# Two of the six transfers that stack Q are begun by ScalarE instead of SyncE, in a four-layer cross-attention kernel

## The chip, the cores and the metric

The kernel runs on one core of a Trainium2 chip. The time is device microseconds of one execution; lower is better. The kernel before takes 7005.38 us, the median of three runs (7003.78 to 7006.66).

## The reference

Four cross-attention layers run one after the other on 32 sequences of 256 positions by 256 features. Layer 0 has 16 heads of 64; layers 1, 2 and 3 have 16 heads of 16. Layer 3 holds a self-attention and a cross-attention. What matters here are the projections of the small-head layers and their scores:

```
def _L2_xattn_ref(query, key_value, W_qkv, b_qkv, W_o, b_o, ln_gamma, ln_beta):
    ...
            Q = (query @ Wq.T + bq).reshape(B, Sq, N_HEADS, D_K).transpose(0, 2, 1, 3)
            K = (key_value @ Wk.T + bk).reshape(B, Skv, N_HEADS, D_K).transpose(0, 2, 1, 3)
            V = (key_value @ Wv.T + bv).reshape(B, Skv, N_HEADS, D_K).transpose(0, 2, 1, 3)
            scores = jnp.einsum('bhqd,bhkd->bhqk', Q.astype(jnp.float32), K.astype(jnp.float32))
            scores = scores / np.sqrt(D_K)
            attn = jax.nn.softmax(scores, axis=-1)
            ...
            output = context @ W_o.T + b_o
    ...
    x = _L0_xattn_ref(x, ctx_1024, ctx_1024, mask_BxSxS2_bf0, ...)
    x = _L1_xattn_ref(ctx_1024, ctx_1024, x, mask_Bx1x1xS2_if1, ...)
    x = _L2_xattn_ref(x, ctx_1024, ...)
    x = _L3_xattn_ref(x, ctx_1024, mask_1x1xSxS_bk0, ...)
```

## The kernel before

The 32 sequences are worked through two at a time, as streams 0 and 1 (`s`). One turn of the main loop holds one pair's layers 1 to 3 and, interleaved with them, layer 0 of the next pair. Fifteen turns run in a loop (`BODY`), with a short start (`FIRST`, layer 0 alone) and a last turn written apart (`LAST`). The order of the steps is a string of digits written out by hand (`ORDER`); every engine walks the same list and executes its own part of each step, so each engine's order is fixed and the engines wait for each other through semaphores.

The attentions with heads of 16 are called L1, L2, SA and CA. In each, step `Q` (and likewise `K`) is done so:

- TensorE projects into a PSUM buffer `misc`.
- ScalarE writes the result, rounded, as the high part (`Q_HI`, a quarter of `inner[s]`), two ACTIVATEs (L987 in L1, L990 otherwise), and raises `kq_hi[s]`.
- VectorE writes the rest as the low part (`Q_LO`, L1102 or L1105), once `kq_hi[s]` is up, and frees the PSUM buffer.
- SyncE stacks the parts into `q_st[s]` (for K: `k_wide[s]`) by six DMA transfers (L584; L569 for K). Each reads 128 partitions of 256 numbers and writes 16 partitions of 2048 numbers, 128 KB. Partition `64 * j + 16 * term` is where it begins: `j` is the half of the heads, and terms 0 and 2 are the high part of Q, term 1 the low part. In L1 two more small transfers for each tensor write penalty rows (L577, L560).

Step `X` then makes the scores (L796) from `q_st` and `k_wide` and VectorE takes their largest (L1111); step `MT` brings these maxima back into a row of `q_st` (L1006 on ScalarE, L590 on SyncE), and step `E` makes the scores again (L773), which ScalarE exponentiates (L942, or L939 in L1). Layer 0 has its own steps: `K0` and `Q0` (L979 on ScalarE, L1092 on VectorE), `P0` (exponentials L951, then shares L1133 and L1137 on VectorE), `TP` (transposes L819, copies L958 on ScalarE and L1145 on VectorE), `PV0` (L744), `C0` (L965). Step `T` writes a layer's context (L1013 on ScalarE in L2, SA and CA), which the output projection (L683) reads.

SyncE issues all DMA transfers of the kernel before, in one queue. It waits for the last reader of the scores, then for `kq_hi`, and ahead of the low part for VectorE.

Of the kernel before, what the change touches and what calls it, by code (L numbers as in the profile page):

```python
# [7 lines left out]
F32 = mybir.dt.float32  # L8
# [225 lines left out]
def build(nc, t):  # L234

    with ExitStack() as ctx:
# [68 lines left out]
        q_st = [sb(f"q_st{s}", [P, PAIRS, S], F32R) for s in two]  # L305
# [22 lines left out]
        Q_HI, Q_LO, K_HI, K_LO = range(4)  # L328
# [40 lines left out]
        kq_hi = each("kq_hi", lambda seg, s: count(seg, s, "K", "Q"))  # L369
# [49 lines left out]
        def wait_scores_read(eng, w, s, a):  # L419

            e = last_unit(w, s, a)
            eng.wait_ge(wide_free[e % 2].sem, wide_free[e % 2].at(w, e // 2 + 1))
# [63 lines left out]
        def settle(eng):  # L486


            eng.sem_inc(settled, 1)
# [5 lines left out]
        def _(sp):  # L495
# [13 lines left out]
            for s in two:  # L509
                for j in range(2):  # L510
                    at = 64 * j + MAX_ROW
# [19 lines left out]
            def steps(w):  # L531
                for st in w.seg.steps:
# [13 lines left out]
                    elif st.kind in ("W6", "W1"):  # L546
                        for x in two:
                            wait_used(sp, w, w.seg.last_use["F2", x, a, 0])
                            settle(sp)
                        to_f, to_g = ("w5f", "w5g") if st.kind == "W6" else ("w1f", "w1g")  # L550
                        sp.dma_start(wf[:, :, :], t[to_f]).then_inc(ff_dma.sem, 16)
                        sp.dma_start(wg[:, :, :], t[to_g]).then_inc(ff_dma.sem, 16)
                    elif st.kind == "K":
                        wait_scores_read(sp, w, s, a)
                        settle(sp)
                        if a == L1:
                            sp.wait_ge(pen1_ready[s].sem, pen1_ready[s].at(w, 2))
                            for j in range(2):
                                at = 64 * j + PENALTY_ROW
                                sp.dma_start(k_wide[s][at:at + 1, :, :].bitcast(F32),  # L560
                                             pen1_row[s].bitcast(F32).unsqueeze(1).to_broadcast([1, PAIRS, S])
                                             ).then_inc(k_dma[s].sem, 16)
                        sp.wait_ge(kq_hi[s].sem, kq_hi[s].at(w, w.seg.kq_no["K", s, a] + 1))
                        for term, part in ((0, K_HI), (1, K_HI), (2, K_LO)):
                            if part == K_LO:
                                wait_result(sp, w, "K", s, a)
                            for j in range(2):
                                at = 64 * j + 16 * term
                                sp.dma_start(k_wide[s][at:at + 16, :, :].bitcast(F32), split(s, part)[:, j, :].bitcast(F32)  # L569
                                             ).then_inc(k_dma[s].sem, 16)  # L570
                    elif st.kind == "Q":
                        wait_scores_read(sp, w, s, a)
                        settle(sp)
                        if a == L1:
                            for j in range(2):
                                at = 64 * j + PENALTY_ROW
                                sp.dma_start(q_st[s][at:at + 1, :, :].bitcast(F32), ones).then_inc(q_dma[s].sem, 16)  # L577
                        sp.wait_ge(kq_hi[s].sem, kq_hi[s].at(w, w.seg.kq_no["Q", s, a] + 1))
                        for term, part in ((0, Q_HI), (2, Q_HI), (1, Q_LO)):
                            if part == Q_LO:  # L580
                                wait_result(sp, w, "Q", s, a)
                            for j in range(2):
                                at = 64 * j + 16 * term
                                sp.dma_start(q_st[s][at:at + 16, :, :].bitcast(F32), split(s, part)[:, j, :].bitcast(F32)  # L584
                                             ).then_inc(q_dma[s].sem, 16)
                    elif st.kind == "MT":
                        wait_result(sp, w, "MT", s, a)
                        for j in range(2):
                            at = 64 * j + PENALTY_ROW
                            sp.dma_start(q_st[s][at:at + 2, :, :].bitcast(F32),  # L590
                                         neg_max_t[s][H * j:H * j + H, :].bitcast(F32)).then_inc(m_dma[s].sem, 16)
                    elif st.kind == "OUT":
                        b = w.i * STREAMS + ((w.turn - 1) * STREAMS + s)
                        sp.wait_ge(out_ready[s].sem, out_ready[s].at(w, 1))
                        settle(sp)
                        sp.dma_start(t["out"][bass.ds(b, 1)].rearrange("b (k p) s -> p (b k) s", p=P), y_t[s][:, :, :]
                                     ).then_inc(out_dma[s].sem, 16)
# [323 lines left out]
        def _(act):  # L921
# [6 lines left out]
            def steps(w):  # L928
                for st in w.seg.steps:
# [52 lines left out]
                    elif kind in ("K", "Q"):  # L982
                        wait_misc_full(act, w, u)
                        part = split(s, K_HI if kind == "K" else Q_HI)
                        for m in range(KT):
                            if a == L1:
                                ins = nc.scalar.activation(part[:, m, :], misc[b][:, m, :], ACT.Identity)  # L987
                            else:
                                name = {L2: "b2", SA: "b3", CA: "b4"}[a] + kind.lower()
                                ins = fn(part[:, m, :], misc[b][:, m, :], ACT.Identity, bias=col(name, m))  # L990
                        ins.then_inc(kq_hi[s].sem, 1)
                    elif kind == "V0":
                        wait_v0_read(act, w, s, a)
                        for tt in range(QT):
                            b = (u + tt) % BANKS
                            wait_misc_full(act, w, u + tt)
                            nc.scalar.copy(v0[:, tt, :, :], flat(b).rearrange("p (h c) -> p h c", h=H0)
                                           ).then_inc(misc_free[b].sem, 1)
                    elif kind == "V":
                        wait_v_read(act, w, s, a)  # L1000
                        wait_misc_full(act, w, u)
                        nc.scalar.copy(v_heads(s)[:, :, :, 0:16], misc[b][:, :, :].rearrange("p t (h c) -> p t h c", h=H)
                                       ).then_inc(misc_free[b].sem, 1)
                    elif kind == "MT":
                        wait_misc_full(act, w, u)
                        nc.scalar.copy(neg_max_t[s], misc[b][0:2 * H, 0, :]).then_inc(misc_free[b].sem, 1)  # L1006
                    elif kind == "T":
                        wait_misc_full(act, w, u)
                        for m in range(KT):
                            if a == L1:  # L1010
                                ins = nc.scalar.activation(inner[s][:, m, :], misc[b][:, m, :], ACT.Identity)
                            else:
                                ins = fn(inner[s][:, m, :], misc[b][:, m, :], ACT.Identity,  # L1013
                                         bias=col({L2: "b2v", SA: "b3v", CA: "b4v"}[a], m))
                        ins.then_inc(misc_free[b].sem, 1)
                    elif kind == "LNb":
                        wait_misc_full(act, w, u)
                        dst = y_t[s] if a == 3 else x_t[s]
                        for m in range(KT):
                            ins = fn(dst[:, m, :], misc[b][:, m, :], ACT.Identity, bias=col(f"be{a}", m),  # L1020
                                     scale=col(f"g{a}", m))
                        ins.then_inc(misc_free[b].sem, 1)
                    elif kind == "F1" and n % 2 == 0:
                        wait_misc_full(act, w, u)
                        if a == 1 and n == 2:
                            wait_k_stacked(act, w, s, L2)
                        for half_ in range(2):
                            m = 2 * n + half_
                            ins = fn(inner[s][:, m, :], misc[b][:, half_, :], ACT.Relu,
                                     bias=col("b1f" if a == 1 else "b5f", m))  # L1030
                        ins.then_inc(misc_free[b].sem, 1)
# [249 lines left out]
```

## Time and profile before

| what | value |
|---|---|
| median of three runs | 7005.38 us (7003.78 to 7006.66) |
| the profiled execution's own time | 7004.05 us |
| its span, first to last instruction | 7002.2 us |
| TensorE busy | 6258.2 us, 89% of the span |
| VectorE busy | 3478.7 us, 50% |
| ScalarE busy | 2969.7 us, 42% |
| mean granted TensorE clock | 0.974 of full |
| DMA | 325.17 MB, mean 46 GB/s |

TensorE is the engine to watch: where it is idle, time is lost, and idle time of the others costs nothing by itself. The profiled execution takes 1.3 us less than the median of the runs. One turn lasts some 427 us (the same wide matmul row comes back at 442.15, 869.35 and 1296.03 us in the chain of work that ended last).

### The profile page before, as it was taken

The page shows a single profiled execution, that of the slowest core. Times are in us where ns is not written, and L with a number is a line of the kernel's source. Part 1 is how long each engine was busy: PE and PEld are TensorE (multiplying, and loading weights), DVE is VectorE, ACT ScalarE, POOL GpSimd, SP SyncE. Part 2 cuts the span into 40 slices and gives each one's busy share as a digit, 9 for nine tenths or more (in the row PEclk, how much of TensorE's full clock was granted, in tenths as well). Part 3 has the DMA queues.
Part 4 walks back from the last instruction along what each step waited for, and adds up shares of the span by engine and source line. Part 5 has one row for each costly group of instructions (what it writes and reads, how often), then busy time and mean ns, then how long its engine had stood idle before and what let it go on. Part 6 is the DMA issues. An engine that isn't in the chain of part 4 may idle for free.

```text
span 7002.2 us, 113691 instructions
## 1 busy us (share of the span) xinstructions
PE 6258.2 (89%) x41758; PEld 4107.9 (59%) x41758; DVE 3478.7 (50%) x7306; ACT 2969.7 (42%) x6465; POOL 215.8 (3%) x464
## 2 busy tenths in 40 slices
PE   5798998989989899898989989899898998989978
PEld 3555656556655566556556565565655656556555
DVE  3455554545555454554545545555454554545444
ACT  2343543444434344443444434354344443444433
POOL 0000000000000000000000000000000000000000
PEclk9899999999999999999999999999999999999989
DMA  1223223322233221332222232322332223322233
GB/s 65 39 48 52 39 34 55 53 46 44 30 70 41 46 48 38 53 41 46 49 48 46 38 55 48 51 40 33 55 53 46 44 30 70 41 46 48 41 46 40
DMA packets 292265, 325.17 MB, mean 46 GB/s; under 512 B 43312, under 2 KB 282736, under 8 KB 283504
## 3 DMA queue, kind: packets, MB, share of 16 engines
q1 hardware_dynamic: 291696, 317.53, 27.8%
q8 instruction: 364, 5.96, 0.4%
q14 instruction: 205, 1.68, 0.1%
HBM read 102.42 MB, written 8.39 MB: 16 GB/s over the span
## 4 chain that ended last, share of the span: by engine, by line
PE 64%; DVE 10%; ACT 7%; issue 7%; DMA 4%; SPq 3%; POOL 1%; DVEq 0%; ACTq 0%; POOLq 0%
PE misc L683 28%; PE acc L709 6%; DVE neg_max L1111 5%; PE wide L773 4%; PE wide L796 3%; PE acc L744 3%; PE misc L842 3%; PE misc L691 3%; PE wide L728 2%; ACT probs L951 2%; PE misc L819 2%; DMA q_st<-inner 2%; PE misc L868 2%; SPq L584 2%; PE misc L878 2%
## 5 line engine op out<-in xcount | busy, mean ns | idle before, releaser
L1111 DVE TENSOR_REDUCE neg_max<-wide 128x4 f32<-128x1024 f32 x1024 | 1217.3, 1221 | 465.4 <-PE wide L796 461.1
L942 ACT ACTIVATE probs<-wide 128x1024 f32<-128x1024 f32 x768 | 784.9, 1027 | 407.0 <-PE wide L773 318.8
L796 PE MATMUL wide<-k_wide,q_st 63*128 63x256 f32 x4096 | 495.4, 335 | 210.8 <-DMA k_wide<-inner 115.5
L709 PE MATMUL acc<-probs,v 128*32 128x256 f32 x8192 | 616.3, 391 | 32.1 <-ACT probs L942 25.1
L796 PEld LDWEIGHTS wide<-k_wide,q_st 63*128 63x128 f32 x4096 | 314.5, 196 | 535.3 <-issue 354.8
L951 ACT ACTIVATE probs<-wide,top 128x256 f32<-128x256 f32 x1024 | 470.8, 476 | 218.9 <-DVE top L1127 204.2
L773 PE MATMUL wide<-q_st,k_wide 64*128 64x256 f32 x4096 | 494.6, 327 | 41.5 <-ACT probs L942 13.3
L773 PEld LDWEIGHTS wide<-q_st,k_wide 64*128 64x128 f32 x4096 | 302.8, 186 | 364.6 <-issue 259.0
L683 PE MATMUL misc<-x_t,wf 128*128 128x256 f32 x2048 | 474.8, 384 | 2.6
L1127 DVE TENSOR_REDUCE top<-wide 128x2 f32<-128x512 f32 x512 | 329.4, 685 | 284.5 <-PE wide L728 284.5
L803 PE MATMUL misc<-pen,ident_b 128*128 128x512 bf16 x1560 | 437.1, 395 | 37.6 <-issue 29.2
L683 PE MATMUL misc<-inner,wg 128*128 128x256 f32 x2048 | 455.7, 381 | 1.2 <-issue 1.0
L683 PEld LDWEIGHTS misc<-x_t,wf 128*128 128x128 f32 x2048 | 379.0, 190 | 79.7 <-issue 20.3
L683 PEld LDWEIGHTS misc<-inner,wg 128*128 128x128 f32 x2048 | 384.1, 190 | 55.6 <-issue 1.8
L1179 DVE TENSOR_SCALAR rows<-misc,mean_var,small 128x256 f32<-128x256 f32 x448 | 223.1, 540 | 278.6 <-POOL small L635 278.6
L744 PE MATMUL acc<-probs_t,v 128*64 128x256 f32 x2048 | 283.7, 398 | 71.9 <-DVE probs_t L1145 64.0
L819 PE MATMUL misc<-ident,probs 128*128 128x128 f32 x2048 | 282.8, 280 | 72.6 <-DVE probs L1137 61.1
L1020 ACT ACTIVATE x_t<-misc,cols 128x256 f32<-128x256 f32 x384 | 196.2, 565 | 347.7 <-PE misc L691 347.7
L709 PEld LDWEIGHTS acc<-probs,v 128*32 128x32 f32 x8192 | 180.6, 109 | 237.6 <-ACT probs L942 73.9
L1118 DVE RECIPROCAL small<-misc 128x8 f32<-128x8 f32 x512 | 104.1, 203 | 421.1 <-PE misc L878 419.3
L939 ACT ACTIVATE probs<-wide,small 128x1024 f32<-128x1024 f32 x256 | 281.7, 1116 | 67.6 <-PE wide L773 54.8
L819 PEld LDWEIGHTS misc<-ident,probs 128*128 128x128 f32 x2048 | 230.2, 142 | 136.4 <-issue 88.1
(120 smaller groups left out, 9010.8 us busy)
## 6 DMA issues: line engine op xcount, KB each, us to landing
q_st<-inner SPq DMA_DIRECT2D x768, 128.0 KB
k_wide<-inner SPq DMA_DIRECT2D x768, 128.0 KB
wf<-in_w1f SPq DMA_DIRECT2D x16, 1024.0 KB, 4.8
wg<-in_w1g SPq DMA_DIRECT2D x16, 1024.0 KB, 7.4
wf<-in_w5f SPq DMA_DIRECT2D x16, 1024.0 KB, 4.8
wg<-in_w5g SPq DMA_DIRECT2D x16, 1024.0 KB, 6.9
c_t<-in_ctx_t SPq DMA_DIRECT2D x32, 256.0 KB, 2.9
x_t<-in_x_t SPq DMA_DIRECT2D x32, 256.0 KB, 3.4
```

Of the source, the lines that this page charges most:

```text
L683: ins = mm(misc[b][:, half_, :], w[:, k, m * P:m * P + P], x[:, k, :], start=k == 0, stop=k == n - 1)
L709: ins = mm(acc[r:r + SLOT, 0:S], v16[s][:, kt, h:h + SLOT], probs[d][:, j, pp, :], start=kt == 0, stop=kt == QT - 1, skip_group_check=True)
L744: ins = mm(acc[64 * j:64 * j + 64, 0:S], v0[:, kt, 2 * n + j, :], probs_t[z % 2][:, j, kt, :], start=kt == 0, stop=kt == QT - 1, skip_grou ...
L773: ins = mm(wide[d][:, j, pp, :], k_wide[s][rr, p, keys], q_st[s][rr, p, :], start=a != SA and pp == 0, stop=True, skip_group_check=True)
L796: ins = mm(wide[d][:, j, qt, :], q_st[s][rr, n, qt * P:qt * P + P], k_wide[s][rr, n, :], start=a != SA and qt == 0, stop=True, skip_group_ ...
L803: mm(flat(b), ident_b[:, :], pen3[:, :, :], start=True, stop=True)
L819: ins = turn(misc[b][:, kt, qt * P:qt * P + P], probs[d][:, j, qt, kt * P:kt * P + P], ident[:, :])
L939: ins = fn(probs[d][:, :, :, :], wide[d][:, :, :, :], ACT.Exp, bias=pen1_col[s][:, kt:kt + 1], scale=SCALE[a])
L942: ins = fn(probs[d][:, :, :, :], wide[d][:, :, :, :], ACT.Exp, scale=SCALE[a])
L951: ins = fn(probs[d][:, j, qt, :], wide[d][:, j, qt, :], ACT.Exp, bias=top[z % 2][:, j, qt:qt + 1], accum_out=total[z % 2][:, j, qt:qt + 1])
L1111: v.tensor_reduce(neg_max[s][:, :, PAIRS + n::H].rearrange("p t j -> p j t"), wide[d][:, :, :, :], AX_X, ALU.max, negate=True).then_inc(wi ...
L1127: v.tensor_reduce(top[z % 2][:, j, :], wide[d][:, j, :, :], AX_X, ALU.max, negate=True).then_inc(top_ready[z % 2].sem, 1)
```

## The change

ScalarE begins the two transfers of the high part with `j` = 1 (terms 0 and 2) on its own DMA queue, directly behind the two ACTIVATEs that write the high part. It waits first for the last reader of the scores of the attention before, and for its own `kq_hi`. SyncE keeps the two of the high part with `j` = 0 and the two of the low part. The same six transfers, of the same size, are made.

```
                         for term, part in ((0, Q_HI), (2, Q_HI), (1, Q_LO)):
                             if part == Q_LO:
                                 wait_result(sp, w, "Q", s, a)
-                            for j in range(2):
+                            for j in ((0, 1) if part == Q_LO else (0,)):
                                 at = 64 * j + 16 * term
                                 sp.dma_start(q_st[s][at:at + 16, :, :].bitcast(F32), split(s, part)[:, j, :].bitcast(F32)
                                              ).then_inc(q_dma[s].sem, 16)
...
                         ins.then_inc(kq_hi[s].sem, 1)
+                        if kind == "Q":
+                            wait_scores_read(act, w, s, a)
+                            settle(act)
+                            act.wait_ge(kq_hi[s].sem, kq_hi[s].at(w, w.seg.kq_no["Q", s, a] + 1))
+                            for term in (0, 2):
+                                at = 64 + 16 * term
+                                nc.scalar.dma_start(q_st[s][at:at + 16, :, :].bitcast(F32),
+                                                    part[:, 1, :].bitcast(F32)).then_inc(q_dma[s].sem, 16)
```

Added lines move ScalarE's later line numbers by 8: L1013 before is L1021 after.

On ScalarE, in the loop's turn where the Q of SA is written for stream 0, before:

```order
261 L462 REGISTER_ALU
262 L990 ACTIVATE inner<-misc,cols 128x256 x2
263 L1013 ACTIVATE inner<-misc,cols 128x256 x2
264 L462 REGISTER_ALU
265 L990 ACTIVATE inner<-misc,cols 128x256 x2
```

and of the changed kernel:

```order
267 L462 REGISTER_ALU
268 L990 ACTIVATE inner<-misc,cols 128x256 x2
269 L995 REGISTER_ALU
270 L998 DMA q_st<-inner 16x8x256 x2
271 L1021 ACTIVATE inner<-misc,cols 128x256 x2
272 L462 REGISTER_ALU
273 L990 ACTIVATE inner<-misc,cols 128x256 x2
```

The two transfers now stand between the write of Q's high part and the write of the context that the output projection of the other stream reads.

On SyncE, where Q and then K of L1 are stacked for stream 0, before:

```order
51 L584 DMA q_st<-inner 16x8x256 [waits kq_hi_0]
52 L584 DMA q_st<-inner 16x8x256 x3
53 L476 REGISTER_ALU
54 L584 DMA q_st<-inner 16x8x256 [waits misc_free_2]
55 L584 DMA q_st<-inner 16x8x256
56 L557 REGISTER_ALU [waits wide_free_0]
57 L560 DMA k_wide<-row_tile 1x8x256 [waits pen1_ready_0]
```

and of the changed kernel:

```order
51 L584 DMA q_st<-inner 16x8x256 [waits kq_hi_0]
52 L584 DMA q_st<-inner 16x8x256
53 L476 REGISTER_ALU
54 L584 DMA q_st<-inner 16x8x256 [waits misc_free_2]
55 L584 DMA q_st<-inner 16x8x256
56 L557 REGISTER_ALU [waits wide_free_0]
57 L560 DMA k_wide<-row_tile 1x8x256 [waits pen1_ready_0]
```

Two transfers fewer stand ahead of K's on SyncE's queue; the waits stay. TensorE's order is the same in both kernels.

## Rows read from the trace of the kernel before

**Rows 1.** The page: the span, and busy time of each engine

```profile
span 7002.2 us, 113691 instructions
PE 6258.2 (89%) x41758; PEld 4107.9 (59%) x41758; DVE 3478.7 (50%) x7306; ACT 2969.7 (42%) x6465; POOL 215.8 (3%) x464
```

**Rows 2.** Waits, whole span: us in total, times, longest

```profile
PE wide L796 <- DMA k_wide<-inner: 115.5, 15, 7.9
...
DVE mean_var L1175 <- DVE stats L1170: 28.4, 185, 0.2
```

**Rows 3.** Line L584, SyncE's issue of Q's transfers: ns min/median/max

```profile
L584 SPq DMA_DIRECT2D q_st<-inner x768: 547/602/1494, 239.7 to 6925.1; - x192
```

**Rows 4.** Timeline, L1 in one turn: start, us, engine, instruction, [idle before <- releaser]

```profile
1520.44 4.02 SPq L584 DMA_DIRECT2D q_st<-inner  x6
...
1522.78 0.66 ACT L987 ACTIVATE inner<-misc 128x256 fp32r<-128x256 f32 x2 [2.37 <-PE misc L852]
...
1526.24 3.89 SPq L569 DMA_DIRECT2D k_wide<-inner  x6
...
1536.02 1.22 PE L796 MATMUL wide<-k_wide,q_st 63*128 63x256 f32 x8 [7.71 <-DMA k_wide<-inner]
...
1548.67 0.51 PE L796 MATMUL wide<-k_wide,q_st 63*128 63x256 f32 x4 [0.40 <-DMA q_st<-inner]
...
1549.54 0.36 ACT L1006 CAST row_tile<-misc 32x256 fp32r<-32x256 f32 x1 [9.60 <-PE misc L873]
```

**Rows 5.** Windows of 1 us there: span, busy per engine, PEclk, DMA share, GB/s

```profile
1522.00:1523.00 1.00, 1.00 (x6) 0.51 (x4) 0.25 (x2) 0.22 (x1) 0.45 (x2) 1.00 0.79 206
1524.00:1525.00 1.00, 0.43 (x4) 0.43 (x5) 0.94 (x5) 0.00 (x0) 0.00 (x0) 1.00 1.18 124
...
1534.00:1535.00 1.00, 0.00 (x0) 0.00 (x0) 0.00 (x0) 0.00 (x0) 0.00 (x0) 0.50 1.17 121
...
1548.00:1549.00 1.00, 0.60 (x6) 0.30 (x4) 0.46 (x1) 0.00 (x0) 0.00 (x0) 1.00 1.09 291
```

**Rows 6.** Timeline, Q of L2, stream 0

```profile
1624.45 0.48 ACT L951 ACTIVATE probs<-wide,top 128x256 f32<-128x256 f32 x1
...
1627.04 0.84 ACT L979 ACTIVATE k<-misc,cols 128x256 fp32r<-128x256 f32 x2 [0.66 <-PE misc L683]
...
1627.28 0.17 DVE L1133 RECIPROCAL share<-total 128x4 f32<-128x4 f32 x1
...
1629.54 0.65 PE L819 MATMUL misc<-ident,probs 128*128 128x128 f32 x4 [0.44 <-DVE k L1092]
```

**Rows 7.** Timeline, Q of L2, stream 1

```profile
1665.61 0.58 ACT L958 COPY probs_t<-misc 128x512 f32<-128x512 f32 x1
1665.74 3.83 SPq L584 DMA_DIRECT2D q_st<-inner  x6
...
1667.36 1.08 PE L744 MATMUL acc<-probs_t,v 128*64 128x256 f32 x8 [0.30 <-DVE probs_t L1145]
```

**Rows 8.** Timeline, Q of SA, stream 0

```profile
1723.13 0.84 ACT L1013 ACTIVATE inner<-misc,cols 128x256 f32<-128x256 f32 x2
...
1724.37 1.89 PE L683 MATMUL misc<-inner,w2o 128*128 128x256 f32 x8
```

**Rows 9.** Timeline, ScalarE's next work behind Q of SA (stream 1) and CA (both)

```profile
1759.88 0.59 ACT L1002 COPY v<-misc 128x512 f32<-128x512 f32 x1 [0.89 <-PE misc L868]
...
1801.65 1.02 ACT L942 ACTIVATE probs<-wide 128x1024 f32<-128x1024 f32 x1 [0.71 <-PE wide L773]
...
1809.70 0.50 PE L796 MATMUL wide<-k_wide,q_st 63*128 63x256 f32 x4 [0.31 <-DMA q_st<-inner]
...
1833.32 1.02 ACT L942 ACTIVATE probs<-wide 128x1024 f32<-128x1024 f32 x1 [0.52 <-PE wide L773]
...
1834.24 0.58 ACT L958 COPY probs_t<-misc 128x512 f32<-128x512 f32 x1
...
1835.16 1.08 PE L744 MATMUL acc<-probs_t,v 128*64 128x256 f32 x8 [0.43 <-DVE probs_t L1145]
```

## The prediction

> **What bounds the kernel now.** Start with the page's busy times: TensorE is busy for 89% of the span, VectorE for 50%, ScalarE for 42% [rows 1]. So TensorE sets the time, and a stall of ScalarE counts only where TensorE then waits for it. Next come the waits. The longest single one of TensorE on a transfer is at the first scores of L1, for `k_wide`: 115.5 us in the 15 turns of the loop, up to 7.9 us each [rows 2]. The timeline of one turn shows why [rows 4]: SyncE begins Q's six transfers at 1520.44, K's six at 1526.24 to 1530.13, and TensorE starts only at 1536.02, after 7.71 us of idleness. The last issue is over for 5.9 us by then, so issuing is not what it waits for. The windows say what is: from 1524 on the DMA engines are full (share 1.17 to 1.18) and move 121 to 124 GB/s [rows 5]. 128 KB at 124 GB/s is 1.06 us, and issuing one takes 0.64 us (3.83 us for six, median 0.60 each) [rows 3, 7]. At this place the transfers themselves are the limit.
>
> **What the change takes from the DMA side.** The bytes stay. If the two queues only share a fixed 124 GB/s, K lands when it did. But 124 GB/s is not all that the engines can do: the same windows show 206 GB/s in the first microsecond of the burst, before the backlog, and 291 GB/s at 1548, when loads that spread over 128 partitions run beside the last stacking transfers [rows 5]. Each stacking transfer writes only 16 partitions; on one queue they go one after the other, so all engines press on the same 16. With two queues, a transfer into the lower half of `q_st` (`j` = 0, SyncE) and one into the upper half (`j` = 1, ScalarE) can run side by side. If they do fully, the two moved transfers cost nothing and K lands 2 x 1.06 = 2.1 us earlier. Bounds: 0 and 2.1 us a turn. I take 2.1, because a rate that changes from 124 to 291 with the shape of the target points to the target, not to the engines.
>
> The Trainium skill has this as a rule (SBUF — State Buffer, "Door 1: The DMA port swizzle"): the rate follows how many of 16 ports the partitions reach, and 16 consecutive ones reach four, at 27.2 GB/s each, 109 GB/s as an estimate from that page; the trace's 124 GB/s is near it. [...] Against the change speaks the same skill's DMA: Bandwidth & Descriptors, "Issuing engines are not separate DMA queues": initiating on several engines saves only sequencer time; by that sentence the sum would take 0 here.
>
> At the L1 stage of stream 1 TensorE waits 0.40 us for `q_st` [rows 4]; an earlier landing takes that: 0.4 us. In CA, stream 0, it waits 0.31 us for `q_st` [rows 9]; that is netted below. Other layers' scores do not wait for Q, so an earlier landing gives nothing there.
>
> **What it adds on ScalarE.** ScalarE's stream is in order. After each Q it waits for its own write, begins two transfers, and only then goes on. No row shows ScalarE issuing a transfer. The nearest: VectorE waiting for its own result, 28.4 us / 185 = 0.15 us [rows 2]; SyncE's issue, 0.64 us each [rows 7]. So 0.15 + 1.28, and I add some 0.07 for the next instruction to get going: 1.5 us a stage. Below, 0.2 us (the wait alone, if issuing is handed off and does not hold the engine); above, 2.8 us (0.15 + 4 x 0.64 + 0.1, if SyncE's and ScalarE's issues take turns). The nearest row is SyncE's own issue, so 1.5.
>
> Behind ScalarE's two transfers stands whatever comes next in its order. The eight Q stages of a turn, one by one:
>
> - L1, both streams: the next work comes 2.37 us later (stream 0) and 9.60 us later (stream 1) [rows 4]. Cover is larger than 1.5: 0.
> - L2, stream 0: the four exponentials L951 follow at once (1624.45); they end 0.66 us before 1627.04, at 1626.38, and VectorE takes the shares at 1627.28, so 0.9 us are slack. The shares move by 0.6, the low part of `k` behind them on VectorE too, and TensorE waits for exactly that at 1629.54 [rows 6]: +0.6.
> - L2, stream 1: the copy L958 (1665.61, 0.58 us) follows at once. Q's write ends near 1665.72, so it would run from 1667.2 to 1667.8; TensorE's L744 starts at 1667.36 now and would at about 1667.9 [rows 7]: +0.55.
> - SA, stream 0: the context write L1013 (1723.13, ends 1723.97) follows at once; TensorE's projection from it starts at 1724.37 without waiting [rows 8]. Now the write ends at 1723.25 + 1.5 + 0.84 = 1725.6, and TensorE starts at 1725.65: +1.3.
> - SA, stream 1: Q's write ends at 1758.99; L1002 (0.59 us) moves from 1759.88 to 1760.5 [rows 9] and pushes the next exponentials by 0.15: +0.15.
> - CA, stream 0: L942 has 0.71 us of idle time before it [rows 9]; the copy of the context sums behind it comes late and TensorE by about 0.4, of which the 0.31 us of waiting for `q_st` 8 us later swallows most: +0.1.
> - CA, stream 1: L942 has 0.52 us before it; it ends at 1835.3, L958 (0.58) at 1835.85, and TensorE's L744, now at 1835.16 [rows 9], starts at 1835.95: +0.8.
>
> Sum: 0.6 + 0.55 + 1.3 + 0.15 + 0.1 + 0.8 = 3.5 us a turn. Once late, TensorE stays late: its work is a fixed order with an idle share of 11% in all [rows 1], and most of its waits hang on work that TensorE itself feeds.
>
> **The sum.** Per turn -2.1 - 0.4 + 3.5 = +1.0 us; 15 turns and the last one, which has the same eight stages in another order: 16 x 1.0 = +16 us. The profiled execution takes 7004.05 us (span 7002.2 [rows 1]), which is 1.3 us under the median, less than this sum can tell: 7004 + 16 = **7020 us**.
>
> **Rivals.**
>
> - *No overlap of the halves.* The DMA side gives 0 for K and 0.1 of the 0.4; cost 3.5 stays, with 0.3 more in CA: about +3.1 to +3.6 a turn, +50 to +58, 7054 to 7062. For it: the share is already above 1 in the backlog [rows 5], as of engines that are full. Against it: 206 and 291 GB/s in the same view.
> - *Issues take turns.* ScalarE is held for 2.8 us: every stage with cover under 2.8 loses 1.3 more, six stages, +7.8; total +8.8 a turn, +141, 7145. No row shows two issuers; for it speaks only that some issues take 1494 ns against a median of 602 [rows 3]. The Trainium skill (Perfetto Trace Analysis, "DMA Instruction — HWDGE") says the descriptor generator is locked for exclusive use; if both engines lock one, this is what it gives.
> - *Faster: the transfers overlap and the stalls are swallowed.* The one mechanism is ScalarE's hold: cost and gain are equal where it is about 1.1 us (the 3.5 us at 1.5 fall by some 2.6 us per us of hold at first, as the covers of 0.9 and 0.5 us come to suffice). If issuing on ScalarE holds it 0.2 us, the stages cost about 0.1 in all, and a turn saves 2.4: -38, 6966. At a hold of 0.9, or if half of TensorE's lateness is swallowed by its later waits, it is -0.7 a turn: -12, 6992.
> - *Nothing changes.* Gain and loss within 14 us of each other: between the cases.
>
> **How the numbers follow.** A measurement of this kernel can tell about 0.2%, 14 us. Chances: the sum as it stands, +16 with 0 to +32 around it, 0.38; no overlap, 0.22; turns, 0.09; swallowed in part, -12 to 0, 0.18; short hold, 0.13. Slower: nearly all of the second and third and over half of the first, 0.54; same: the rest of the first and most of the fourth, 0.27; faster: the short hold and some of the fourth, 0.19. The range leaves out the case of turns and the end of the short hold: 6975 to 7062. The likeliest case alone: 7004 to 7036.
>
> **What would show it.** In the timeline of the changed kernel: ScalarE's queue with two issues of 0.6 us behind each Q; the wait before L796 in L1 at 5.6 us instead of 7.71, with windows above 150 GB/s in the first 2 us of the burst; TensorE idle for 1.2 us before the projection from the context in SA, stream 0, where it does not wait now; waits of 0.6 to 0.9 us before L819 of L2 and L744. The prediction is wrong if ScalarE's issues take 0.1 or 1.2 us, if the L1 wait stays at 7.7 us, or if the lateness does not last to the end of the turn.

## The result and the profile after

The changed kernel takes 7066.17 us (median of 6 runs, 7060.78 to 7073.6). The kernel before took 7006.02 us beside it (6 runs, 7000.96 to 7007.7). The ratio is 1.0088, 95% interval 1.0076 to 1.0101: slower by 60 us, and 4 us beyond the upper end of the predicted range.

The page of the changed kernel: its span, the busy time of each engine, and the two DMA queues (q10 is ScalarE's):

```profile
span 7071.8 us, 113849 instructions
PE 6270.2 (89%) x41758; PEld 4114.6 (58%) x41758; DVE 3477.1 (49%) x7306; ACT 2974.0 (42%) x6465; POOL 216.3 (3%) x464
q1 hardware_dynamic: 254832, 283.96, 24.8%
q10 hardware_dynamic: 36864, 33.57, 3.5%
```

The work is as it was [rows 1]: no engine's busy time moved by more than 12 us, and the span grew by 69.6 us. So most of the loss, 57.6 us, is idle time of TensorE; in the other 12 it is busy, with the same matmuls (the last section has the clock). The waits of TensorE say where (us in total, times, longest):

```profile
PE wide L796 <- DMA k_wide<-inner: 115.0, 15, 7.9
PE acc L744 <- ACT probs_t L958: 37.5, 32, 1.3
PE misc L683 <- ACT inner L1021: 17.5, 18, 1.0
```

The first answers to [rows 2] and has not moved: 115.5 us before, 115.0 now. The other two are new. Before, TensorE waited 1.9 us in all for the copy L958 and 2.6 us for the context write (L1013 before, L1021 now). Each is an instruction of ScalarE that comes first or second behind the two added transfers. A third wait grew with them, that of the transposes L819 for VectorE's `k`, from 11.3 to 20.6 us.

The added issues by themselves (ns min/median/max) show a price that no row of before could show:

```profile
L998 ACTq DMA_DIRECT2D q_st<-inner x256: 554/614/1589, 243.0 to 6992.1; - x128
```

**L1, where the gain was expected.** The timeline of the turn of [rows 4]:

```profile
1538.06 2.88 SPq L584 DMA_DIRECT2D q_st<-inner  x4
1538.06 1.25 ACTq L998 DMA_DIRECT2D q_st<-inner  x2
...
1540.40 0.66 ACT L987 ACTIVATE inner<-misc 128x256 fp32r<-128x256 f32 x2 [2.37 <-PE misc L852]
...
1542.83 3.87 SPq L569 DMA_DIRECT2D k_wide<-inner  x6
...
1553.84 1.22 PE L796 MATMUL wide<-k_wide,q_st 63*128 63x256 f32 x8 [7.91 <-DMA k_wide<-inner]
...
1566.95 0.50 PE L796 MATMUL wide<-k_wide,q_st 63*128 63x256 f32 x4 [0.73 <-DMA q_st<-inner]
```

ScalarE's two transfers begin at the same instant as SyncE's, and SyncE is done with issuing Q after 2.88 us instead of 4.02. Yet TensorE's wait for K is 7.91 us, where it was 7.71. The windows (columns as in [rows 5]) say why. The first two microseconds of the burst, from its first packet on, in the kernel before:

```profile
1521.70:1522.70 1.00, 1.00 (x6) 0.77 (x5) 0.42 (x3) 0.00 (x0) 0.22 (x1) 1.00 0.70 181
1522.70:1523.70 1.00, 0.48 (x3) 0.00 (x0) 0.18 (x1) 0.66 (x2) 0.71 (x1) 1.00 1.06 171
```

and in the changed kernel, with a later window:

```profile
1539.30:1540.30 1.00, 1.00 (x6) 0.78 (x6) 0.44 (x3) 0.00 (x0) 0.22 (x1) 1.00 1.04 231
1540.30:1541.30 1.00, 0.49 (x3) 0.00 (x0) 0.17 (x1) 0.66 (x2) 0.71 (x2) 1.00 1.17 121
...
1550.00:1551.00 1.00, 0.00 (x0) 0.00 (x0) 0.00 (x0) 0.00 (x0) 0.00 (x0) 0.50 1.17 122
```

Two issuers fill the engines sooner, 231 GB/s against 181, and the next microsecond gives it back, 121 against 171: over both it is the same. From there on one queue or two move 120 to 124 GB/s. So the prediction's sign, windows above 150 GB/s in the first 2 us, says nothing here: the kernel before shows them too. K's transfers begin about 1 us earlier behind Q's first than before (4.77 against 5.80 us in this turn), yet from the first packet of the burst to the last one ahead of TensorE's start it is 14.3 us in both kernels (median of the 15 turns).

The packets of this turn lie so: ScalarE's first transfer from 1539.3 us, SyncE's first from 1539.8, ScalarE's second from 1540.4 to 1541.8, then SyncE's alone. The two queues take turns by whole transfers and mix only where one follows the other.

**The Q stages behind L1.** Five pieces of the same turn. L2, stream 0:

```profile
1644.55 1.47 ACTq L998 DMA_DIRECT2D q_st<-inner  x2
...
1646.20 0.47 ACT L951 ACTIVATE probs<-wide,top 128x256 f32<-128x256 f32 x1 [1.68 <-issue]
...
1648.17 0.18 DVE L1141 RECIPROCAL share<-total 128x4 f32<-128x4 f32 x1 [0.84 <-ACT probs L951]
1648.45 0.60 PE L691 MATMUL misc<-ident,rows 128*128 128x128 f32 x4
...
1650.44 1.36 PE L819 MATMUL misc<-ident,probs 128*128 128x128 f32 x8 [1.39 <-DVE k L1100]
```

The chain of the prediction can be read off: ScalarE idle for 1.68 us with "issue" as the cause, VectorE 0.84 us late for the shares, TensorE waiting 1.39 us where it waited 0.44 [rows 6]. Of these 0.95 us, TensorE gets some 0.3 back at once, since its next wait for `k`, 0.31 us in the kernel before, is gone. TensorE's rows of before that this and the next comparisons need, the last one from CA, stream 0:

```profile
1628.50 0.60 PE L691 MATMUL misc<-ident,rows 128*128 128x128 f32 x4
...
1630.51 0.66 PE L819 MATMUL misc<-ident,probs 128*128 128x128 f32 x4 [0.31 <-DVE k L1092]
...
1810.41 1.08 PE L744 MATMUL acc<-probs_t,v 128*64 128x256 f32 x8 [0.21 <-DVE probs_t L1145]
```

L2, stream 1, and SA, stream 0:

```profile
1686.39 1.47 ACTq L998 DMA_DIRECT2D q_st<-inner  x2
...
1687.96 0.59 ACT L958 COPY probs_t<-misc 128x512 f32<-128x512 f32 x1 [1.60 <-issue]
1688.87 1.08 PE L744 MATMUL acc<-probs_t,v 128*64 128x256 f32 x8 [1.18 <-ACT probs_t L958]
...
1744.79 1.22 ACTq L998 DMA_DIRECT2D q_st<-inner  x2
1746.06 0.84 ACT L1021 ACTIVATE inner<-misc,cols 128x256 f32<-128x256 f32 x2 [1.29 <-issue]
...
1747.04 1.97 PE L683 MATMUL misc<-inner,w2o 128*128 128x256 f32 x8 [0.99 <-ACT inner L1021]
```

CA, both streams:

```profile
1826.60 0.44 PE L878 MATMUL misc<-ident,summed 128*128 128x128 f32 x2 [0.33 <-ACT summed L970]
...
1833.46 1.08 PE L744 MATMUL acc<-probs_t,v 128*64 128x256 f32 x8 [0.60 <-DVE probs_t L1153]
...
1859.01 1.08 PE L744 MATMUL acc<-probs_t,v 128*64 128x256 f32 x8 [1.25 <-ACT probs_t L958]
```

To price a stage, take the same row in both traces and subtract the starts. The transposes L691 ahead of L2's first wait are 19.95 us late by then (1648.45 against 1628.50). L744 of L2, stream 1, is 21.51 us late (1688.87 against 1667.36 [rows 7]), the projection of SA 22.67 (1747.04 against 1724.37 [rows 8]), the last L744 23.85 (1859.01 against 1835.16 [rows 9]). Nothing is swallowed on the way: the turn loses 3.90 us between the first and the last of these. With the same subtraction in all 15 turns, each loses 3.6 to 4.1 us behind L1, 59 us of the 69.6. The growth at each place, over the turns of the loop:

| Q stage | predicted | measured, usual turn |
|---|---|---|
| L2, stream 0 | 0.6 | 0.67 (0.91, then 0.24 given back) |
| L2, stream 1 | 0.55 | 0.86 |
| SA, stream 0 | 1.3 | 1.22 |
| SA, stream 1 | 0.15 | 0 |
| CA, stream 0 | 0.1 | 0.40 |
| CA, stream 1 | 0.8 | 0.82 |
| sum | 3.5 | 3.97 |

### The profile page after: what moved, and what is told of

Read it like the earlier page. It is cut to its first block, busy times and chain, and to the rows that moved or that the text cites. A ratio compares the mean times of both kernels' runs of the same rounds, so it can differ in the third digit from the quotient of the medians.

```text
span 7071.8 us, 113849 instructions
## 1 busy us (share of the span) xinstructions
PE 6270.2 (89%) x41758; PEld 4114.6 (58%) x41758; DVE 3477.1 (49%) x7306; ACT 2974.0 (42%) x6465; POOL 216.3 (3%) x464
## 4 chain that ended last, share of the span: by engine, by line
PE 63%; DVE 10%; ACT 8%; issue 7%; DMA 4%; SPq 2%; ACTq 1%; POOL 1%; DVEq 0%; POOLq 0%
PE misc L683 27%; PE acc L709 6%; DVE neg_max L1119 4%; PE wide L773 4%; PE acc L744 3%; PE wide L796 3%; PE misc L842 3%; PE misc L691 3%; ACT probs L951 3%; PE wide L728 2%; PE misc L819 2%; PE misc L868 2%; PE misc L878 2%; ACT probs L942 2%; DMA q_st<-inner 2%
## 5 line engine op out<-in xcount | busy, mean ns | idle before, releaser
L796 PE MATMUL wide<-k_wide,q_st 63*128 63x256 f32 x4096 | 495.2, 335 | 205.0 <-DMA k_wide<-inner 115.0
L744 PE MATMUL acc<-probs_t,v 128*64 128x256 f32 x2048 | 284.1, 399 | 101.7 <-DVE probs_t L1153 58.4
L819 PE MATMUL misc<-ident,probs 128*128 128x128 f32 x2048 | 284.3, 282 | 82.9 <-DVE probs L1145 61.2
L819 PEld LDWEIGHTS misc<-ident,probs 128*128 128x128 f32 x2048 | 231.6, 143 | 146.7 <-issue 78.1
```

The lines of the kernel that those rows point to most:

```text
L744: ins = mm(acc[64 * j:64 * j + 64, 0:S], v0[:, kt, 2 * n + j, :], probs_t[z % 2][:, j, kt, :], start=kt == 0, stop=kt == QT - 1, skip_grou ...
L796: ins = mm(wide[d][:, j, qt, :], q_st[s][rr, n, qt * P:qt * P + P], k_wide[s][rr, n, :], start=a != SA and qt == 0, stop=True, skip_group_ ...
L819: ins = turn(misc[b][:, kt, qt * P:qt * P + P], probs[d][:, j, qt, kt * P:kt * P + P], ident[:, :])
```

## Experiments

Two questions stand: does ScalarE's hold make the whole loss, and why did the DMA side give nothing? The kernel before was measured again on each chip. Kernels 1 to 4 ran beside 7012.09 us, kernels 5 and 7 to 9 on another chip beside 7010.02, kernel 6 on a third beside 7008.04.

**1. ScalarE waits, but issues nothing.** Kernel before, with the changed kernel's waits on ScalarE and a wait more for the counter to settle; all transfers stay on SyncE.

```
                         ins.then_inc(kq_hi[s].sem, 1)
+                        if kind == "Q":
+                            wait_scores_read(act, w, s, a)
+                            settle(act)
+                            act.wait_ge(kq_hi[s].sem, ...)
+                            settle(act)
```

> All six transfers of Q stay on SyncE as before; ScalarE only waits, behind each write of Q's high part, for its own write, and issues nothing. Theory (the two issues of 0.6 us each hold ScalarE): the wait alone holds it some 0.15 us, which every stage's cover takes: 0 to +6 us against before. Rival (draining ScalarE's pipeline and starting it again is what costs): a good half of the 60 us comes back, +30 us or more.

Measured: 7010.52 us, ratio 0.9995 (0.9984 to 1.0007). The timeline at Q of SA, stream 0, in this kernel:

```profile
1732.79 0.84 ACT L990 ACTIVATE inner<-misc,cols 128x256 fp32r<-128x256 f32 x2 [2.15 <-PE misc L683]
...
1733.74 0.84 ACT L1018 ACTIVATE inner<-misc,cols 128x256 f32<-128x256 f32 x2
```

The context write starts 0.11 us behind the end of Q's write. Waiting costs nothing that can be measured (the interval is -0.16% to +0.07%); what holds ScalarE is the issuing.

**2 and 3. The change in L1 alone, and everywhere but in L1.**

```
-                            for j in ((0, 1) if part == Q_LO else (0,)):
+                            for j in ((0,) if part == Q_HI and a == L1 else (0, 1)):
...
-                        if kind == "Q":
+                        if kind == "Q" and a == L1:
```

and for the other kernel the same lines with `a != L1`.

> ScalarE begins the two transfers in L1 alone (both streams, 2 of 8 stages of a turn), where it has 2.4 and 9.6 us of cover; in L2, SA and CA SyncE begins all six. Theory (cost only where ScalarE's next work follows closely, and no gain from the second queue because the stacking rate stays at about 124 GB/s): within 8 us of before, the wait for k_wide in L1 stays at 7.7 us. Rival A (second queue lets the halves overlap and the gain was eaten elsewhere): 20 to 35 us faster than before, wait 5.6 us. Rival B (the second queue disturbs the stacking and TensorE's clock behind it): 10 to 20 us slower.

> The counterpart: ScalarE begins the two transfers in L2, SA and CA alone, 6 of 8 stages. Theory: the whole loss stands here, stage by stage 0.67 + 0.86 + 1.22 + 0 + 0.40 + 0.82 = 3.97 us a turn, times 16 = +63 us, 7069 us. Rival B of the kernel with L1 alone (the disturbance is in L1): +45 us or less.

Measured: L1 alone 7007.65 us, 0.9994 (0.9985 to 1.0003); all but L1 7062.53 us, 1.0067 (1.005 to 1.0084). The waits of the first, TensorE for K's transfers:

```profile
PE wide L796 <- DMA k_wide<-inner: 116.1, 15, 7.9
```

The loss lies behind L1, in the places of the table: in the second kernel they cost 0.7, 0.8 to 0.9, 1.2, 0, 0.4 and 0.8 us, in the sum over the 15 turns 58 us, against 59 in the changed kernel. Its medians alone are less sharp: +50 us, where the theory had 63 and the rival at most 45, and the interval, +35 to +59, takes in the rival's value and ends short of the theory's. So it is the trace that shows it. In L1 the change costs nothing, as its cover of 2.37 and 9.60 us [rows 4] says, and brings nothing: the wait is the same 7.7 us a turn.

**4. The same transfers on one queue, to partitions four apart.** Kernel before; each transfer still moves 128 KB into 16 partitions, but into every fourth of the 64 of its half.

```
-PENALTY_ROW, MAX_ROW = 62, 63
+PENALTY_ROW, MAX_ROW = 59, 63
...
-                                at = 64 * j + 16 * term
-                                sp.dma_start(q_st[s][at:at + 16, :, :]...
+                                at = 64 * j + term
+                                sp.dma_start(q_st[s][at:at + 61:4, :, :]...
```

(the same for `k_wide`, and `q_st[s][at:at + 5:4, :, :]` for the maxima).

> The kernel before, all transfers on SyncE, but each stacking transfer of Q and K writes 16 partitions four apart (64 j + term + 4 r) instead of 16 consecutive ones; the penalty and maximum rows move to 59 and 63. Same bytes, same number of transfers, same matmuls. Theory (the limit of 124 GB/s is the narrow target): the windows of the L1 burst rise to 180 GB/s or more, then SyncE's issue of 0.64 us per 128 KB is the next limit, the wait for k_wide falls from 7.7 to about 3.5 us, and the time falls by 16 x 4.2 = 67 us to some 6940. Rival (the DMA engines or the packets of 1 KB are the limit whatever the target): 120 to 125 GB/s and no change.

Measured: 6924.15 us, 0.9867 (0.985 to 0.9885). Its waits:

```profile
PE wide L796 <- DMA k_wide<-inner: 55.5, 15, 4.1
```

The timeline of L1, and windows in that stretch:

```profile
1509.91 3.98 SPq L584 DMA_DIRECT2D q_st<-inner  x6
...
1521.52 1.22 PE L796 MATMUL wide<-k_wide,q_st 63*128 63x256 f32 x8 [3.65 <-DMA k_wide<-inner]
```

```profile
1511.20:1512.20 1.00, 1.00 (x6) 0.69 (x5) 0.48 (x3) 0.00 (x0) 0.17 (x1) 1.00 0.75 193
1512.20:1513.20 1.00, 1.00 (x5) 0.39 (x3) 0.12 (x1) 0.37 (x2) 0.76 (x2) 1.00 0.70 205
...
1519.00:1520.00 1.00, 0.00 (x0) 0.00 (x0) 0.00 (x0) 0.00 (x0) 0.00 (x0) 1.00 0.78 214
```

In the backlog the rate goes from 124 to 214 GB/s, and the share of the DMA engines falls from 1.18 to 0.78. The prediction was right that the shape of the target limits the transfers. The engines now run dry between issues: 128 KB in 0.64 us of issuing is 205 GB/s, near the 205 to 214 measured. The Trainium skill (SBUF — State Buffer, "Door 1: The DMA port swizzle") has the rate follow the ports that the partitions reach; partitions four apart reach eight where 16 in a row reach four, and the step from 124 to 214 agrees with it. The gain, 88 us, is larger than the 67 expected: 60.0 are the shorter wait for K and 18.0 shorter waits for `q_st` (22.4 to 4.4 us in all); the other 10 were not followed up.

**5. One transfer of the high part on ScalarE, not two.**

```
-                            for j in ((0, 1) if part == Q_LO else (0,)):
+                            for j in ((0,) if term == 0 else (0, 1)):
...
-                            for term in (0, 2):
+                            for term in (0,):
```

> As the changed kernel, but ScalarE begins only one of the two transfers (term 0, upper half) in each stage, SyncE five. The dose: ScalarE is held for 0.8 us instead of 1.4. Theory (each stage costs the hold less its cover, the covers worked out from the hold of 1.4: 0.7 in L2 stream 0, 0.5 in L2 stream 1, 0.2 in SA stream 0, 1.0 in CA stream 0, 0.6 in CA stream 1): 0.1 + 0.25 + 0.6 + 0 + 0.2 = 1.1 us a turn, +18 us against before. Rival (the loss is proportional to the number of transfers on the second queue): +31 us.

Measured: 7040.23 us, 1.0044 (1.0029 to 1.0059): +30 us. Its issue on ScalarE (ns):

```profile
L998 ACTq DMA_DIRECT2D q_st<-inner x128: 555/573/665, 237.7 to 6951.2; - x128
```

Behind L1 its stages cost 0.6 us at SA, stream 0, 0.15 at CA, stream 1, and next to nothing elsewhere, 0.8 a turn or 13 us in all: with a hold of 0.8 to 0.9 us the slacks of 0.9 and 0.5 us suffice, except at SA, stream 0, which has nearly none. The +30 us are thus the rival's value (+31), and not the theory's +18. The other 17 us lie in L1, by the trace: TensorE waits there for K 118.0 us over the 15 turns (115.5 before) and for `q_st` 12.4 us (7.5 before), and the granted clock falls a second time in 13 of 15 turns (below). Experiment 6 decides between the two.

**6. Experiment 5 without L1.** As 5, with `a != L1` in both conditions.

> ScalarE begins one transfer (term 0, upper half) in L2, SA and CA, none in L1. The kernel with one transfer in every stage took 31 us more than before where 18 were expected; its trace puts 0.83 us a turn on the five stages behind L1, as the covers say, and the rest at L1 (a longer wait for q_st of stream 1 and a second fall of the granted clock in 14 of 15 turns). Theory (cover decides, and the rest was L1's own): 16 x 0.83 = +13 us against before, 3 to 20. Rival (the loss goes by the number of transfers): 6/8 of +31, +23 us or more, with the same second falls of the clock.

Measured: 7020.85 us, 1.0021 (1.0012 to 1.003), +13 us, and 5 second falls of the clock. That is the sum of its stages behind L1 and not the +23 of a loss by the number of transfers, so the surplus of experiment 5 does belong to L1. Why one transfer there costs more than two (experiment 2: nothing) stays open.

**7 to 9. Spread targets and two issuers.** By experiment 4 issuing should be the limit once the targets are spread. On top of it, ScalarE begins its two transfers in L1 alone (7); everywhere (8); and in L1 K's two of the high part with `j` = 1 too (9).

```
+                            for j in ((0,) if part == Q_HI and a == L1 else (0, 1)):
...
+                        if kind == "Q" and a == L1:
...
+                                at = 64 + term
+                                nc.scalar.dma_start(q_st[s][at:at + 61:4, :, :]...
```

> The kernel with spread targets (6924 us), and ScalarE begins two of Q's six transfers in L1 alone. Theory (with spread targets SyncE's issue of 0.64 us each is the limit of the L1 burst, and ScalarE has the cover there): K lands 1.28 us earlier, the wait for k_wide falls from 3.65 to 2.4 us, 16 x 1.28 = 20 us faster than with spread targets, about 6904 us. Rival (the second queue is of no use in either layout): 6924 us.

> The kernel with spread targets and the change as it was, in all eight stages. Theory: 1.28 us gained in L1, 3.97 us lost in the other stages, +2.7 us a turn, +43 us against spread targets, 6967 us. Rival (a faster landing repays the issues elsewhere too): 6924 us or less.

> The kernel with spread targets, and in L1 ScalarE begins the two upper-half transfers of the high part for Q and for K. Theory: SyncE's queue ahead of K's landing is four issues shorter than with spread targets alone, 2 x 1.28 = 2.6 us less waiting, unless ScalarE's hold behind K (cover 1.8 us) moves stream 1's norm: 30 to 40 us faster than spread targets, 6885 to 6894 us. Rival (the DMA engines are the limit again at 210 GB/s): no better than with Q alone, 6904 us.

Measured: (7) 6885.68 us, 0.9823 (0.9808 to 0.9839); (8) 6946.47 us, 0.9912 (0.9894 to 0.9931); (9) 6884.14 us, 0.9817 (0.9801 to 0.9833). The wait of (7) for K, its timeline in L1, and its windows there (the last two are for the clock, in the last section):

```profile
PE wide L796 <- DMA k_wide<-inner: 40.2, 15, 3.0
```

```profile
1500.84 2.81 SPq L584 DMA_DIRECT2D q_st<-inner  x4
1500.84 1.23 ACTq L998 DMA_DIRECT2D q_st<-inner  x2
...
1511.49 1.22 PE L796 MATMUL wide<-k_wide,q_st 63*128 63x256 f32 x8 [2.66 <-DMA k_wide<-inner]
```

```profile
1502.10:1503.10 1.00, 1.00 (x6) 0.71 (x5) 0.54 (x3) 0.00 (x0) 0.11 (x1) 1.00 0.97 282
1503.10:1504.10 1.00, 1.00 (x6) 0.42 (x4) 0.06 (x1) 0.31 (x2) 0.82 (x2) 1.00 1.03 277
...
1511.00:1515.00 4.00, 3.51 (x14) 2.49 (x15) 2.36 (x2) 0.24 (x1) 0.00 (x0) 0.57 0.51 138
1515.00:1519.00 4.00, 3.26 (x24) 1.55 (x22) 3.55 (x5) 0.42 (x2) 0.00 (x0) 1.00 0.72 195
```

With spread targets the second issuer does help: 282 and 277 GB/s in the first two microseconds of the burst against 193 and 205, a wait of 2.66 us against 3.65, and 36 us more gain than in experiment 4 (124 us against 88, each beside its own kernel before). Only 15 of the 36 us are the shorter wait, and 20 were expected; with it the time at half clock falls by 75 us. Begun everywhere (8), ScalarE's transfers cost 61 us again, 16 turns of 3.8: the hold is the same loss on top of either target. Kernel (8) lies between its theory (6967 us) and its rival (6924) because the gain in L1 is that of (7) and not the 1.28 us a turn that the theory took. Moving K's issues as well (9) meets the number expected (6885 to 6894 us) but not its reason: it is no better than (7), although its wait falls to 35.2 us in all. Kernel (7) is 1.8% faster than the kernel before and beats the changed one.

Of the 124 us that (7) gains, 75 are the shorter wait for K (115.5 to 40.2 us) and 18.5 shorter waits for `q_st` (22.4 to 3.9 us; 7.5 of them stood in L1). The rest, some 30 us, may be the granted clock: the time at half clock falls from 362 to 244 us of the span. That last part was not tried by itself.

## Why the prediction was wrong

**The step that failed is the gain on the DMA side**: "With two queues, a transfer into the lower half of `q_st` (`j` = 0, SyncE) and one into the upper half (`j` = 1, ScalarE) can run side by side", worth 2.1 + 0.4 us a turn. Measured: 0. The wait for K is 7.7 us before, after and with the change in L1 alone, the first two microseconds of the burst move as much as before, and the backlog stays at 120 to 124 GB/s. The premise held (experiment 4: the target's shape sets the rate of the backlog), but it does not follow that a second queue into other partitions is served beside the first. It would have had to be, for the gain; the packets show turns of whole transfers instead. Why the engines serve them so was not tried and stays open. "For it: the share is already above 1 in the backlog", which the text had put under the rival of no overlap, was the row to believe: 1.17 in [rows 5] with one queue, 1.17 with two. The 206 and 291 GB/s that spoke against the rival say what the engines do with other loads or before a backlog, not what a second queue adds to this one.

The Trainium skill (DMA: Bandwidth & Descriptors, "Issuing engines are not separate DMA queues") says that a second initiator only saves sequencer time. That is what happened, in both directions: no shorter wait for K in L1 before the spread, and 15 us less of it once issuing was the limit.

**The sum without that step** is the rival "no overlap of the halves", +50 to +58, which had 0.22. Measured are 3.97 us a turn, 16 x 3.97 = +63, and +60 between the medians. The result lies above that rival's end, +58, because two stages cost 0.3 us a turn more than their terms (below).

**The 0.4 us at `q_st` of L1, stream 1**, was not gained either: the wait is 0.73 us in the turn shown, and 8.7 us over the 15 turns where it was 7.5.

**The hold of ScalarE, 1.5 us, was right**: 1.68, 1.60 and 1.29 us in the rows above, of which 1.22 or 1.47 is issuing. The two ends fell: issuing is not handed off (0.2), and the two issuers do not take turns in full (2.8). SyncE begins its first issue within 0.01 us of ScalarE's in every piece shown, and a pair then takes 1.22 or 1.25 us in two of them and 1.47 us in two; which of the two it is goes by the stage, in every turn (1.46 to 1.48 us in both streams of L2 and in CA, stream 0), and the rows do not explain why. By the lock of the Trainium skill (Perfetto Trace Analysis, "DMA Instruction — HWDGE") the pair would have been near the upper end. The trace shows little of it: these 0.25 us, and in L1 2.88 us for SyncE's four issues where four of 0.64 would be 2.56. Only one pair of the 128 took 2.2 us.

**Stage by stage** the method of reading slack from the rows held: all six stages are within 0.31 us. SA, stream 0, is the clearest: 1.3 predicted from a row without a wait, 1.22 measured. Off were L2, stream 1 (0.86 for 0.55: L744 starts 0.32 us behind the end of the copy, 1687.96 + 0.59 to 1688.87, where the text allowed 0.1), and CA, stream 0 (0.40 for 0.1). There TensorE first waits 0.33 us for the context sums (L878), where it did not wait before. The 0.31 us of waiting for `q_st` did vanish, as said, but 1.1 us further on TensorE waits 0.60 us at L744 for the copies of `probs_t`, where it waited 0.21, so the gain is lost again.

**That lateness lasts** was right: 3.90 us in the turn shown, 3.6 to 4.1 in every turn, and no later wait gives any back.

## What to carry to other kernels

An issue on ScalarE cost it 0.6 us in its own order, so price an issue on a compute engine by what stands next behind it: 2.4 us of idleness there made it free here, back-to-back work that TensorE reads made it a stall of nearly the full size (1.22 us for a pair). Moving issues helps only where issuing is the limit; compare the time of one transfer at the measured rate (1.06 us here) with the time of one issue (0.64) before expecting anything. A high rate in the first microsecond of a burst proves no gain; compare when the last packet lands. Where the DMA engines' share is above 1 and the rate is far below what the same engines reach elsewhere, try where the bytes land before who begins the transfer, and then read again what limits.

## What the runs showed of the hardware

- Transfers of 128 KB from SBUF into 16 neighbouring partitions run at 120 to 124 GB/s in a backlog, from one queue or two; the first two of a burst are faster (181 GB/s in the first microsecond, 231 with two queues). Into 16 partitions four apart they run at 193 to 214 GB/s from one queue and at 277 to 282 from two.
- ScalarE's issue of such a transfer takes 0.57 us where it is one at a time and 0.61 us in pairs (median), up to 1.59; SyncE's 0.60.
- In each turn TensorE's granted clock falls from 2.4 to 1.2 GHz in the long idleness in L1 and stays there for the first matmuls behind it. Windows of the changed kernel, in which TensorE is idle from 1545.93 to 1553.84 us (the clock is granted at half from 1549.1 to 1559.3), and later in the same turn:

```profile
1546.00:1549.00 3.00, 0.00 (x0) 0.00 (x0) 0.00 (x0) 0.17 (x1) 0.00 (x0) 1.00 1.18 123
1549.00:1553.00 4.00, 0.00 (x0) 0.00 (x0) 0.00 (x0) 0.00 (x0) 0.00 (x0) 0.52 1.17 121
1553.00:1557.00 4.00, 3.17 (x13) 2.40 (x14) 2.33 (x2) 0.00 (x0) 0.00 (x0) 0.50 1.18 123
...
1570.00:1574.00 4.00, 4.00 (x13) 3.27 (x12) 1.75 (x4) 0.84 (x2) 0.00 (x0) 0.62 0.01 4
```

  The first fall is 10.2 us long in 14 of 15 turns, in the kernels before and after alike; with the shorter wait of experiment 7 it is 3.4 us (its windows above: 0.57, then 1.00). The second, 3.4 us long at 1569.6, catches layer 0's projection, 5.41 us for 16 matmuls instead of 3.72. The row of the same turn before, and that of the changed kernel:

```profile
1550.93 3.72 PE L683 MATMUL misc<-c_t,w0k 128*128 128x256 f32 x16
...
1569.21 5.41 PE L683 MATMUL misc<-c_t,w0k 128*128 128x256 f32 x16
```

  A second fall comes in 6 of 15 turns of the changed kernel, in 3 of 15 before, in 13 of experiment 5, in 5 of experiment 6, and in 6 of experiment 1, which issues nothing on ScalarE. What decides it was not tried. At 1.7 us a time it accounts for some 5 us of the 69.6 between the two profiled executions, and for most of what experiment 5 lost in L1. Shorter falls ahead of the long idleness also come and go from turn to turn.
